# Second graph-attention layer: two relations projected first, the third behind them, with its score inputs from W q

**Trace summary.** One profiled execution on the slowest core, in us unless ns is written; L12 is line 12 of the kernel. 1 busy time (PEld: TensorE's weight loads), 2 busy tenths in 40 slices (PEclk: granted clock), 3 DMA queues, 4 the chain that ended last, 5 costly groups with the idle time before them and its releaser, 6 DMA issues.

```text
span 271.9 us, 4929 instructions
## 1 busy us (share of the span) xinstructions
PE 254.2 (93%) x2073; PEld 132.6 (49%) x2073; DVE 147.2 (54%) x261; ACT 91.6 (34%) x155; POOL 85.6 (31%) x74
## 2 busy tenths in 40 slices
PE   8899999999999989899999998799989979988994
PEld 4675864455444542367764222227554443434572
DVE  0845540016999999841028999984541135115423
ACT  2323430033667995320003676751220031012000
POOL 7680000003799999400002687840000000000000
PEclk9999999999999999999999999999999999999998
DMA  7999996995004949100999900007998081000001
GB/s 241 369 403 403 398 391 188 410 400 195 2 0 160 409 134 344 5 2 17 275 406 401 400 14 2 0 2 276 384 402 331 0 302 49 0 2 0 2 0 29
DMA packets 21607, 52.67 MB, mean 194 GB/s; under 512 B 4169, under 2 KB 4937, under 8 KB 21586
## 3 DMA queue, kind: packets, MB, share of 16 engines
q1 hardware_dynamic: 20896, 52.04, 51.9%
q10 hardware_dynamic: 690, 0.34, 0.5%
HBM read 51.39 MB, written 0.20 MB: 190 GB/s over the span
## 4 chain that ended last, share of the span: by engine, by line
PE 58%; POOL 16%; DVE 10%; issue 6%; ACT 4%; DMA 4%; SPq 1%; DVEq 0%; POOLq 0%; ACTq 0%
POOL prod L591 12%; PE ps L1069 12%; PE ps L1037 10%; PE ps L1185 6%; PE ps L1457 6%; POOL W L591 4%; PE ps L1011 4%; PE ps L1084 4%; DMA W<-in_L_gnn_Wg 4%; PE ps L1154 2%; ACT pre L668 2%; DVE prod L877 2%; DVE pre L885 2%; PE ps L1275 2%; PE ps L1523 1%
## 5 line engine op out<-in xcount | busy, mean ns | idle before, releaser
L591 POOL TENSOR_TENSOR prod<-pre,qn 128x768 f32<-128x768 f32 x28 | 55.9, 2018 | 11.5 <-ACT pre L668 11.5
L885 DVE TENSOR_TENSOR pre<-ps,qg 128x768 f32<-128x768 f32 x46 | 42.9, 949 | 2.0 <-PE ps L1261 0.9
L668 ACT ACTIVATE pre<-pre 128x768 f32<-128x768 f32 x46 | 38.7, 847 | 11.9 <-DVE pre L885 11.1
L1185 PE MATMUL ps<-W 128*128 128x384 f32 x96 | 34.4, 489 | 0.2 <-ACT W L443 0.2
L443 ACT COPY W<-ps 128x384 f32<-128x384 f32 x41 | 18.4, 482 | 38.8 <-PE ps L1011 38.6
L668 ACT ACTIVATE ps<-ps 128x768 f32<-128x768 f32 x18 | 14.2, 794 | 29.6 <-PE ps L1261 21.4
L1275 PE MATMUL ps<-prod,rsel 128*32 128x384 f32 x192 | 20.5, 496 | 3.4 <-POOL prod L591 2.7
L1185 PEld LDWEIGHTS ps<-W 128*128 128x128 f32 x96 | 17.4, 190 | 9.9 <-issue 0.9
L1011 PE MATMUL ps<-ident,W 128*128 128x128 f32 x144 | 19.9, 281 | 0.8 <-DMA W<-in_L_gnn_Wg 0.8
L1069 PE MATMUL ps<-W,prod 128*64 128x256 f32 (+1 forms) x240 | 20.6, 328 | 0.0
L1011 PEld LDWEIGHTS ps<-ident,W 128*128 128x128 f32 x144 | 17.3, 145 | 4.1 <-DMA W<-in_L_gnn_Wg 1.4
(11 more groups left out here) (203 smaller groups left out, 317.2 us busy)
## 6 DMA issues: line engine op xcount, KB each, us to landing
W<-in_L_gnn_W SPq DMA_DIRECT2D x9, 2304.0 KB, 10.8
W<-in_L_gnn_W_rel SPq DMA_DIRECT2D x6, 2304.0 KB, 15.5
W<-in_L_gnn_W_root SPq DMA_DIRECT2D x2, 2304.0 KB, 9.7
W<-in_L_gnn_Wq SPq DMA_DIRECT2D x4, 1152.0 KB, 7.9
W<-in_L_gnn_Wg SPq DMA_DIRECT2D x3, 1152.0 KB, 13.5
qn<-in_L_gnn_query_embs SPq DMA_DIRECT2D x4, 384.0 KB, 10.4
W<-in_L_gnn_Wg SPq DMA_DIRECT2D x3, 384.0 KB, 3.9
W<-qg SPq DMA_DIRECT2D x2, 384.0 KB, 5.1
```

Of the source, the lines that this page charges most:

```text
L591: nc.gpsimd.tensor_tensor(prod_of(T), pre_of(T), qn[:, pair_and_node(t)[0], :], ALU.mult).then_inc(prod_p, 1)
L668: nc.scalar.activation(tile, tile, ACT.Sigmoid).then_inc(sig_ready, 1)
L885: nc.vector.tensor_tensor(dst, ring(T), by_half(qg[:, pair_and_node(T % TILES)[0], :]), ALU.add).then_inc(pre_ready, 1)
L1185: ins = nc.tensor.matmul(ps[:, unit_bank(u), 0:HD], qT[:, k, p * P:(p + 1) * P], WgT_q[:, k, c * HD:(c + 1) * HD], start=(k == 0), stop=(k ...
```

**Old kernel.**

- time, median of 3 runs: 273.64 us
- profiled execution: time, span: 273.73 us, 271.9 us
- TensorE clock granted over the span: 0.996 of full
- PE busy: 254.2 us, 93%
- DVE, ACT, POOL busy: 147.2, 91.6, 85.6 us
- second attention layer, first projection matmul to last projection matmul: 229.07 to about 242.8 us
- from there to the end of its attention matmuls: about 242.8 to 251.5 us

**Reference program.**

```python
def rgat_conv(x, W, q, k, b, src, dst, etype, heads, out_ch, n_nodes):
    xr = jnp.einsum('nd,rdf->rnf', x, W)          # 3 relations
    oi = xr[etype, dst]
    oj = xr[etype, src]
    qi = oi @ q
    kj = oj @ k
    alpha = jax.nn.leaky_relu(qi + kj, NEG_SLOPE)
    m = jax.ops.segment_max(alpha, dst, num_segments=n_nodes)
    e = jnp.exp(alpha - m[dst])
    z = jax.ops.segment_sum(e, dst, num_segments=n_nodes)
    a = e / (z[dst] + EPS)
    msg = (a[:, :, None] * oj.reshape(-1, heads, out_ch)).reshape(-1, heads * out_ch)
    out = jax.ops.segment_sum(msg, dst, num_segments=n_nodes)
    return out + b
...
h = rgat_conv(x, W1, q1, k1, b1, src, dst, edge_type, HEADS1, OUT1, n)
h = jax.nn.elu(h)
out = rgat_conv(h, W2, q2, k2, b2, src, dst, edge_type, HEADS2, OUT2, n)
...
x = _layernorm(x + out)
```

**Modification.** The loop over the two attention layers now runs for the first alone, and the second is written out by itself:

- VectorE computes V = W q and W k of relation 0 of the second layer (`v_units`: 12 multiply-and-sum instructions over 128x768, in four places of the two layers before), from q and k loaded as rows spread over all partitions. Six small matmuls of V with nodeT give relation 0's score inputs without its projection.
- Relations 1 and 2 are projected together first, left halves and then right halves; relation 0 follows, interleaved with turning the right halves, the q/k products and the scores.
- The softmax weights are divided by their sum before they are turned; bias and residual are put into the PSUM banks of the attention result ahead of it, and the attention is added on them. The layer norm reads PSUM.
- Two loads of 384 KB each (`qk_rows`) go ahead of the load of L2_W1_1 in the queue; GpSimd clears V.

The diff, cut to its core (the rest writes out the first layer's part of the loop, unchanged, and names semaphores):

```diff
+        vscratch = qn_f[:, 2 * D + KC * R * N:2 * D + KC * R * N + HD].bitcast(BF16)
...
+        qk_rows = [pre[:, c, :] for c in range(2)]
+        V_f = prod[:, 3, 0:KC * GN]
+        V = V_f.rearrange("p (k c) -> p k c", k=KC)
...
+        RGAT2, SCORE2 = 4, 3
...
+        V_UNITS = [(k, c) for k in range(KC) for c in range(2)]
+        V_AT = (3, 3, 4, len(V_UNITS) - 10)
...
-            load("L2_W1_1", a["L2_gnn_W1"][1], reduced, TILES)
+            sp.wait_ge(reduced, TILES)
+            for c, name in enumerate(("q", "k")):
+                sp.dma_start(qk_rows[c], a[f"L2_gnn_{name}2"].rearrange("f o -> o f").to_broadcast([P, D])).then_inc(qk_rows_loaded, 16)
+            load("L2_W1_1", a["L2_gnn_W1"][1])
...
+
+            pool.wait_ge(reduced, TILES)
+            nc.gpsimd.memset(V_f, 0.0).then_inc(v_cleared, 1)
...
+            act.wait_ge(rel_done, 5)
+            nc.scalar.copy(X01[:, HD:D], ps[:, 1, 0:HD]).then_inc(X_out_s, 1)
+            act.wait_ge(X_turned, 5)
+            nc.scalar.copy(XT[:, JC:KC, 0:P], ps[:, 4, 0:HD].rearrange("p (k n) -> p k n", k=JC)).then_inc(XT_out_s, 1)
+            act.wait_ge(shifted, 3)
+            nc.scalar.activation(expd[:, 0:n], leaky[:, 0:n], ACT.Exp, bias=small[:, 16:17]).then_inc(exp_ready, 1)
+            act.wait_ge(wts_turned, 3)
+            nc.scalar.copy(wT2[:, 0:P], ps[0:N, WT2[0], 0:P]).then_inc(wT_out_s, 1)
+            act.wait_ge(rel_done, 6)
+            nc.scalar.copy(X2[:, HD:D], ps[N:P, 2, 0:HD]).then_inc(X_out_s, 1)
...
+            def v_units(stage):
+
+                for _ in range(V_AT[stage]):
+                    k, c = V_UNITS[v_done[0]]
+                    dve.wait_ge(v_cleared, 1)
+                    dve.wait_ge(qk_rows_loaded, 32)
+                    wait_loaded(dve, "L2_W2_0")
+                    if v_done[0]:
+                        dve.wait_ge(v_sum, v_done[0])
+                    nc.vector.tensor_tensor_reduce(vscratch[:, :], W[SLOT["L2_W2_0"]][:, k, :], qk_rows[c], 1.0, 0.0,
+                                                   ALU.mult, ALU.add, V[:, k, c:c + 1]).then_inc(v_sum, 1)
+                    v_done[0] += 1
+
             blocks_out(nodeT, node_turned, nodeT_ready, 3)
+            v_units(0)
...
-                n = R * N
                 blocks_out(nodeT, node_turned, nodeT_ready, 4 + layer)
+                v_units(1)
...
                 dve.wait_ge(X_turned, 3 * layer + 2)
                 nc.vector.tensor_copy(XT[:, 0:JC, 0:P], ps[:, 3, 0:HD].rearrange("p (k n) -> p k n", k=JC)).then_inc(XT_out_v, 1)
+                v_units(2)
                 dve.wait_ge(qk_done, layer + 1)
...
+            blocks_out(nodeT, node_turned, nodeT_ready, 5)
+            v_units(3)
+            dve.wait_ge(rel_done, 4)
+            nc.vector.tensor_copy(X01[:, 0:HD], ps[:, 0, 0:HD]).then_inc(X_out_v, 1)
+            dve.wait_ge(X_turned, 4)
+            nc.vector.tensor_copy(XT[:, 0:JC, 0:P], ps[:, 3, 0:HD].rearrange("p (k n) -> p k n", k=JC)).then_inc(XT_out_v, 1)
+            dve.wait_ge(qk_done, 2)
+            nc.vector.tensor_copy(QKT, ps[:, ACC, 0:n]).then_inc(qkT_ready, 1)
+            dve.wait_ge(score_done, 3)
+            link(nc.vector.tensor_copy(score[:, 0:n], ps[:, SCORE2, 0:n]))
+            link(nc.vector.scalar_tensor_tensor(out=leaky[:, 0:n], in0=score[:, 0:n], scalar=SLOPE, in1=score[:, 0:n],
+                                                op0=ALU.mult, op1=ALU.max))
+            nc.vector.tensor_reduce(small[:, 16:17], leaky[:, 0:n], AX.X, ALU.max, negate=True).then_inc(shifted, 1)
+            dve.wait_ge(exp_ready, 3)
+            link(nc.vector.tensor_tensor_reduce(expd[:, 0:n], expd[:, 0:n], M[:, :], 1.0, 0.0,
+                                                ALU.mult, ALU.add, small[:, 18:19]))
+            link(nc.vector.tensor_scalar(small[:, 18:19], small[:, 18:19], SOFTMAX_EPS, None, ALU.add))
+            link(nc.vector.reciprocal(small[:, 32:33], small[:, 18:19]))
+            nc.vector.tensor_scalar(wts[:, 0:n], expd[:, 0:n], small[:, 32:33], None, ALU.mult).then_inc(wts_ready, 1)
+            dve.wait_ge(wts_turned, 3)
+            nc.vector.tensor_copy(wT1[:, 0:P], ps[:, WT1[1], 0:P]).then_inc(wT_out_v, 1)
+            dve.wait_ge(rel_done, 6)
+            nc.vector.tensor_copy(X2[:, 0:HD], ps[0:N, 2, 0:HD]).then_inc(X_out_v, 1)
+            for part in range(2):
+                dve.wait_ge(att_part, part + 1)
+                stats(wide(RGAT2), part)
+            layer_norm(wide(RGAT2), xa[:, :], 3)
...
-                if layer == 1:
-                    ins = add_nodes(xa, ADDEND)
...
+            turn_nodes(hx, ident, node_turned, made=(x_ready, 4))
+            keep_warm(1, 4)
+            keys = [f"L2_W2_{r}" for r in range(R)]
+            PAIR2, SINGLE2 = slice(N, n), slice(0, N)
+
+            def pair(c, blocks):
+
+                for k in blocks:
+                    h, j = k // JC, k % JC
+                    for r in (1, 2):
+                        ins = nc.tensor.matmul(ps[(r - 1) * N:r * N, c, 0:HD], nodeT[:, j, h * N:(h + 1) * N],
+                                               W[SLOT[keys[r]]][:, k, c * HD:(c + 1) * HD],
+                                               start=(k == BY_BLOCK[0]), stop=(k == BY_BLOCK[-1]), skip_group_check=True)
+                return ins
+
+            def turn_half(c):
+
+                pe.wait_ge((X_out_v, X_out_s)[c], 3)
+                for i in range(JC):
+                    ins = nc.tensor.transpose(ps[:, 3 + c, i * P:(i + 1) * P], X01[:, (c * JC + i) * P:(c * JC + i + 1) * P],
+                                              ident[:, :])
+                ins.then_inc(X_turned, 1)
+
+            def pair_qk(ks):
+
+                for k in ks:
+                    g = k % (P // GN)
+                    ins = nc.tensor.matmul(ps[g * GN:(g + 1) * GN, ACC, PAIR2], qk[:, k, 1, :], XT[:, k, 0:P],
+                                           start=False, stop=(k + P // GN >= KC), skip_group_check=True)
+                return ins
+
+            def attend(wT, X, part, last):
+
+                cols = PARTS_OF[part]
+                for half in range(2):
+                    ins = nc.tensor.matmul(wide(RGAT2)[half * N:(half + 1) * N, cols], wT[:, half * N:(half + 1) * N],
+                                           X[:, half * HD + cols.start:half * HD + cols.stop],
+                                           start=False, stop=last, skip_group_check=True)
+                return ins
+
+            wait_loaded(pe, keys[1])
+            wait_loaded(pe, keys[2])
+            pe.wait_ge(nodeT_ready, 9)
+            pair(0, BY_BLOCK[:2])
+            pe.wait_ge(nodeT_ready, 10)
+            pair(0, BY_BLOCK[2:]).then_inc(rel_done, 1)
+            pair(1, BY_BLOCK[:2])
+            turn_half(0)
+            pair(1, BY_BLOCK[2:4])
+            pe.wait_ge(v_sum, len(V_UNITS))
+            for k in range(KC):
+                g, h, j = k % (P // GN), k // JC, k % JC
+                nc.tensor.matmul(ps[g * GN:(g + 1) * GN, ACC, SINGLE2], V[:, k, :], nodeT[:, j, h * N:(h + 1) * N],
+                                 start=(k == g), stop=(k + P // GN >= KC), skip_group_check=True)
+            pe.wait_ge(XT_out_v, 3)
+            pair_qk(range(JC))
+            pair(1, BY_BLOCK[4:]).then_inc(rel_done, 1)
+
+            wait_loaded(pe, keys[0])
+            single = dict(T=nodeT, w=W[SLOT[keys[0]]], bank=2)
+            nc.tensor.matmul(ps[:, SCORE2, 0:n], ident[:, :], maskb[:, :], start=True, stop=False, skip_group_check=True)
+            project(chunks=BY_BLOCK[:1], last=False, **single)
+            turn_half(1)
+            project(chunks=BY_BLOCK[1:2], first=False, last=False, **single)
+            pe.wait_ge(XT_out_s, 2)
+            pair_qk(range(JC, KC)).then_inc(qk_done, 1)
+            project(chunks=BY_BLOCK[2:3], first=False, last=False, **single)
+            pe.wait_ge(qkT_ready, 2)
+            for half in range(2):
+                nc.tensor.matmul(ps[half * N:(half + 1) * N, SCORE2, 0:n], qsel[:, 1:2].to_broadcast([P, N]), QKT,
+                                 start=False, stop=False, skip_group_check=True)
+            for r in range(R):
+                for half in range(2):
+                    ins = nc.tensor.matmul(ps[half * N:(half + 1) * N, SCORE2, r * N:(r + 1) * N], QKT[:, r * N:(r + 1) * N],
+                                           qsel[:, 0:1].to_broadcast([P, N]), start=False, stop=True, skip_group_check=True)
+            ins.then_inc(score_done, 1)
+            project(chunks=BY_BLOCK[3:], first=False, **single).then_inc(rel_done, 1)
+            add_bias_wide("L2_gnn_b2", RGAT2)
+            add_nodes_wide(xa, RGAT2)
+            pe.wait_ge(wts_ready, 3)
+            nc.tensor.transpose(ps[:, WT1[1], 0:P], wts[:, PAIR2], ident[:, :])
+            nc.tensor.transpose(ps[0:N, WT2[0], 0:P], wts[:, SINGLE2], ident[:, :]).then_inc(wts_turned, 1)
+            keep_warm(1, 0)
+            pe.wait_ge(wT_out_v, 2)
```

(60 more changed lines are left out.)

**Effect.** Run time went down by 1.2%.

The changed kernel took 270.46 us (median of 4 runs, 270.35 to 270.62) against 273.72 us in the same session, 3.26 us less: a ratio of 0.9877, 95% interval 0.9864 to 0.9891. The forecast was 271.5 us, 2.1 us less, and its range ended at 270.6, so the time lies 0.14 us outside it.

The account below looks back on a forecast made before the run. It took the serial chain from projections through scores and softmax to attention as the bound, with TensorE's branch hiding the softmax; attention at 247.4 instead of 249.50 and cancelling later terms gave 2.1 us off: 271.5 us, range 270.6 to 272.6.

Parts of the forecast that it names:

- The third projection goes into the stretch without projections: Second attention layer: relation 0's projection (3.86 us) fills the 6.8 us without projections between last projection matmul and attention.
- Two relations done 9.3 us from the start, the scores 13.9: From 229.07, two relations (7.7 us), one turning (0.9) and q/k insertion (0.7) end at 238.4; scores end at 243.0.
- The division costs 0.7 us: Dividing softmax weights ahead of turning adds about 0.7 us to 2.1 us from copy to exponentials; weights ready at 245.9.
- TensorE is free 3.3 us behind the scores, 17.2 us from the start, and so the softmax is hidden: Behind the scores TensorE has 1.9 us of projection and 1.3 of bias and residual, free at 246.3, after the weights.
- Turning and copying take 1.0 us as before: Between softmax weights and attention: turning and copying take 1.0 us, so attention starts near 247.4 instead of 249.50.
- Behind the attention gains and losses cancel: Dropping the 0.42 us scaling is returned about equally by the norm reading PSUM and fillers ahead of its mean.
- The twelve sums on VectorE cost nothing: Sums of about 1.1 us with waits: 3.3 us ahead of GCN statistics, where VectorE idled 2.98; others in similar waits.
- the two added loads: In the load queue: the two extra loads delay only weights that are needed over 10 us later.

**Why the prediction was right in direction and missed the size.**

The measured gain is 3.26 us, 273.72 to 270.46, and its main cause is where the third relation's projection stands: beside the copies, the scores and the softmax instead of ahead of them. Put back ahead of the other two, with TensorE's wait for the weights filled by eight matmuls whose result is not used (fillers), the changed kernel took 273.47 us and its attention started 2.93 us later; the kernel before took 273.84 us beside it. The forecast was a gain of 2.1 us, to 271.5 us in a range of 270.6 to 272.6. The forecast had the cause of the gain right. It had wrong which branch ends last ahead of the attention, and put TensorE's branch too long, and the time fell 0.14 us below the range. Distances below are from the first projection matmul of this layer in the profiled executions.

- *The third projection goes into the stretch without projections.* Right. With all of it ahead of the other two relations (and fillers in the wait) the attention started 20.35 us from the start of the projections, with the first half ahead 18.41, with all behind 17.42. The half that stands between turning, products and scores is worth 1.0 us of its 1.9, since it also delays the scores; the half behind the scores is worth the full 1.9.
- *Two relations done 9.3 us from the start, the scores 13.9.* Nearly right: 9.24 (238.19 less 228.95), and 13.72 by the end of the last score matmul, 242.67 (242.15 and 0.52 long).
- *The division costs 0.7 us.* Right as a duration: 244.78 to 245.49. The division that came and the turning of the single relation that went away (forecast at 0.9 us) about cancel. With the third projection back ahead of the other two and fillers in the wait, the end of the projections came 0.7 us sooner than in the kernel before (13.11 us against 13.77, by the matmul right behind them), the turning of the weights began 0.7 us later behind the scores' copy (2.82 us against 2.08), and only the way from there to the attention gave 0.15 us (0.83 against 0.98).
- *TensorE is free 3.3 us behind the scores, 17.2 us from the start, and so the softmax is hidden.* This is the step that failed. TensorE was free at 245.43 (the residual matmuls, 244.61 and 0.82 long), 16.5 us from the start and 2.8 behind the scores: the projection went on at 242.50, before the last score matmul had drained at 242.67, and bias and residual took 0.99 us (244.44 to 245.43) where the sum had 1.3. The kernel before already shows the lower figure for the same work: 0.97 us, from 246.22 to 247.19. The weights, ready at 245.49, were last by a hair. Without the division the attention started 0.19 us sooner, without the residual matmuls 0.01, without both 0.76: the softmax is not hidden, it ends last, and if it were shorter, TensorE's work would hold the attention after only 0.2 us.
- *Turning and copying take 1.0 us as before.* They took 0.83 (245.54 to 246.37), 0.98 before. The attention's first matmuls now wait for VectorE's copy alone, and ScalarE's copy is used later; that this is the reason is argued from the program and not tested. The attention started 17.42 us from the start and not 18.3. Of the 0.9 us, the scores' end gave 0.2, the time from there to the turning 0.4 (2.87 us instead of 3.3), and the turning and copying 0.3. The last two hold 0.2 us that rounding up had added: the forecast's own terms put the attention at 18.1 us.
- *Behind the attention gains and losses cancel.* Mis-sized: 0.23 us came. Attention matmuls to first filler took 1.60 us instead of 1.90 (as 256 and 128 columns instead of 192), from there to the first step of the layer norm on the averaged statistics 1.60 instead of 1.73, and from there to the next projection 2.82 instead of 2.62; in that last stretch the norm's two output instructions took 0.86 us reading PSUM and 0.67 before.
- *The twelve sums on VectorE cost nothing.* Right by the trace. One every 1.14 us, against 1.1 estimated; three ahead of the GCN statistics, which start at 198.41 instead of 198.43. From the GCN layer's first projection matmul to that of the second attention layer it is 33.44 us (195.51 to 228.95), and 33.45 before (195.62 to 229.07), so the ten sums up to there delayed nothing, and the last two end at 231.28, ahead of the copy at 233.09. The same two distances show no delay by the two added loads. A run without the sums was not made.

**What to carry to other kernels.**

Where a chain of small steps on several engines follows a block of matmuls, look for a part of the block that only the end of the chain needs, and find a cheap way (here W q on an idle engine) to feed the chain without it. Price the moved work by place: behind the last chunk that the chain waits for it is worth its full length, between the links of the chain only about half here. Take TensorE's own work behind the scores from rows of the same instructions issued back to back: here the projection went on at 242.50 while the last score matmul ended at 242.67, and a sum of separately rounded-up pieces (3.3 us for 2.8) turned round which branch ends last. Where two branches end together, leave a piece out of each alone and then of both (0.19, 0.01 and 0.76 us here).

**What was not expected of the hardware.**

With the third relation's projection put back ahead of the other two and no fillers, a wait of 2.05 us of TensorE, ahead of the turned weights, was followed by a lower granted clock in five of ten executions (mean 0.977 to 0.981, 276.71 to 277.49 us), and by none in the other five (1.000, 273.38 to 274.12 us), with the same program. In the profiled one the attention's 16 instructions took 3.02 us instead of 1.67, and the stretch from 252 to 260 us had a granted clock of 0.59. With eight fillers in that wait all ten executions stayed at 0.996 or more, as did the 20 executions of the changed kernel and its other variants. The page "TensorE: Matmul & The Clock Gate" of the Trainium skill (section "What's actually happening") says that the gate follows how busy TensorE has been of late; these runs agree, with about 3.6 us lost (medians 277.27 and 273.69 us) behind a 2 us wait. Why only half of the executions lost it is not shown. In the changed kernel the projection stands in this stretch, where the kernel before has fillers.
